# Expert gating at the end of an eight-core transformer block: the first group's last residual on GpSimd, ranks taken from the logits

## The chip, the cores and the metric

The kernel runs on all 8 cores of one Trainium2 chip. Every core runs the same program on one sequence of 256 tokens with 128 channels, and the cores exchange nothing. The metric is the device time in microseconds of the slowest core, median of several executions.

## The reference

The block computes four residual steps on x (8 sequences, 256 tokens, 128 channels), each a layer norm, a sublayer, and a layer norm of its result:

```python
x = x + _layernorm(_L0_attn_ref(_layernorm(x), ...))   # gated delta rule, 16 value heads
x = x + _layernorm(_L0_ffn_ref(_layernorm(x), ...))    # per-channel small MLPs
x = x + _layernorm(_L1_attn_ref(_layernorm(x), ...))   # causal attention, relative bias
x = x + _layernorm(_L1_ffn_ref(_layernorm(x), ...))    # mixture of 8 experts, top 2
```

Only the last step is touched:

```python
def _L1_ffn_ref(hidden_states, Wg, We, be):
    x = hidden_states.reshape(T, H)
    probs = jax.nn.softmax(x @ Wg, axis=-1)            # T x 8
    top_vals, top_idx = jax.lax.top_k(probs, 2)        # ties: the lower index first
    gates = top_vals / jnp.sum(top_vals, axis=-1, keepdims=True)
    expert_out = jnp.einsum('th,ehd->etd', x, We) + be[:, None, :]
    sel = expert_out[top_idx, tok, :]
    return jnp.sum(gates[..., None] * sel, axis=1)
```

## The kernel before

A core's 256 tokens are two groups of 128, one token to a partition. `x_res[:, g, :]` is the residual stream of group g. Every engine has its instructions in an order written out by hand; each instruction waits on semaphores for its operands. PSUM is eight banks, handed out in turn by the class `Banks`; `filled_at` and `used_at` name the semaphore value that says that a tile has been written or read out.

The layer norms that close a sublayer are folded into the residual: `x_res` is kept without their shift (mean times reciprocal deviation), which `add_shift` gathers per token in `shift[g]` and which is taken off at the very end.

In the mixture of experts, a group g goes through these functions:

- `moe_logits`, `moe_experts` (TensorE): 8 logits per token in one bank, and the outputs of all 8 experts in two more.
- `moe_top` (VectorE): L1557 takes the largest logit, L1558 writes logit minus that maximum to `prob[g]`.
- `moe_exp` (ScalarE, L1184): the exponential, in place in `prob[g]`.
- `moe_probs` (VectorE): only a wait for that exponential.
- `moe_ranks` (VectorE): L1568 differences of all pairs of the 8 `prob` values (64 columns), L1570 compares them with a table that breaks ties by index, L1571 sums to a rank, L1573 keeps the values with rank under 2, L1574, L1575 and L1576 divide them by their sum. The helper `step` makes each wait for the one before.
- `moe_gates`, `moe_shift` (TensorE L749, ScalarE L1188, TensorE L755): the gates turned, and their product with the expert biases, in the bank `be{g}`.
- `moe_mix` (VectorE, L1586 and L1589): eight scaled additions of expert outputs out of PSUM, even experts into `mixed[g][0]`, odd ones into `mixed[g][1]`.
- `moe_out` (VectorE): L1598 adds the bias product, L1601 adds the two halves, L112 and L114 give mean and variance. `run_root` (ScalarE L118, L120) gives the reciprocal deviation.
- `moe_add` (VectorE): L1608 takes `shift[g]` off `x_res`, L125 normalises `mixed[g][0]` into `delta[g]`, L1613 adds it to `x_res`. SyncE then stores the group to HBM at L852, group 0 first.

The order on VectorE at the end is: `moe_mix(0, ...)`, `moe_top(1)`, `moe_out(0)`, `moe_probs(1)`, `moe_ranks(1)`, `moe_add(0)`, `moe_mix(1, ...)`, `moe_out(1)`, `moe_add(1)`. On ScalarE it is `moe_exp(1)`, `run_root` of group 0, `moe_gates(1)`, `run_root` of group 1. GpSimd's last instruction is the masking of the attention bias at L949, which ends at 71 us.

Of the kernel before, what the change touches and what calls it, by code (L numbers as in the profile page):

```python
# [131 lines left out]
def sandwich(nc, ins, out):  # L132
    with ExitStack() as ctx:
# [96 lines left out]
                                     for n in ("prob", "rank", "chosen", "gates"))  # L230
        above = [sb(f"above{g}", [PART, EXPERTS, EXPERTS]) for g in range(2)]
        gatesT = [sb(f"gatesT{g}", [EXPERTS, PART]) for g in range(2)]
        mixed = [[sb(f"mixed{g}{i}", [PART, WIDTH]) for i in range(2)] for g in range(2)]

        norm_in, norm_delta, norm_f, norm_fo, norm_a, norm_ao, norm_m, norm_mo = (
# [23 lines left out]
        bias_masked = sem("bias_masked")  # L259
        a_normed, scored, exped, recips = sem("a_normed"), sem("scored"), sem("exped"), sem("recips")  # L260
        m_normed, gating, m_exped, mixing = sem("m_normed"), sem("gating"), sem("m_exped"), sem("mixing")
        stored = sem("stored")

        def half(h):
            return slice(h * BANK, (h + 1) * BANK)
# [57 lines left out]
        with nc.Block() as block:  # L323
# [494 lines left out]
            @block.sync  # L818
            def _(sp):

                sp.dma_start(x_res[:], ins["x"].rearrange("g p w -> p g w")).then_inc(in_x, 16)
                sp.dma_start(wqkv[:, KEYS:2 * KEYS], ins["wk0"]).then_inc(in_k, 16)
                sp.dma_start(small[:], ins["small"]).then_inc(in_small, 16)
                sp.dma_start(wba[:], ins["wba"]).then_inc(in_small, 16)
                sp.dma_start(dt_A[:], ins["dt_A"]).then_inc(in_small, 16)
                sp.dma_start(wqkv[:, 0:KEYS], ins["wq0"]).then_inc(in_q, 16)
                sp.dma_start(wqkv[:, 2 * KEYS:], ins["wv0"]).then_inc(in_v, 16)
                sp.dma_start(wv_taps.rearrange("p t c -> p (t c)"), ins["v_taps"].rearrange("t c -> (t c)").unsqueeze(0)
                             .to_broadcast([PART, TAPS * VALS])).then_inc(in_taps, 16)
                sp.dma_start(wz[:], ins["wz"]).then_inc(in_z, 16)  # L830
                for dst, name in ((ffn_cols, "ffn_cols"), (win_rep, "win_rep"), (w2_out, "wout_rep"), (b2_col, "b2"),
                                  (wout_raw, "ffn_wout"), (bout_row, "bout")):
                    sp.dma_start(dst[:], ins[name]).then_inc(in_ffn, 16)
                sp.dma_start(wout[:], ins["wout"]).then_inc(in_out, 16)
                for dst, name in ((wg, "wg"), (be_rows, "be")):
                    sp.dma_start(dst[:], ins[name]).then_inc(in_moe, 16)
                sp.dma_start(wp[:], ins["wp"]).then_inc(in_wp, 16)
                sp.dma_start(we[:], ins["we"]).then_inc(in_we, 16)

                sp.dma_start(bias[:], bass.AP(tensor=ins["distance_rows"].tensor, offset=PART - 1,  # L840
                                              ap=[[SPAN - 1, PART], [PART * SPAN, AHEADS], [1, TOKENS]])
                             ).then_inc(in_bias, 16)

                sp.wait_ge(*banks.filled_at("q1"))
                sp.wait_ge(v_scaled, TAPS)
                sp.wait_ge(*banks.filled_at("z3"))
                for dst, name in ((wq, "wq"), (wk, "wk"), (wv, "wv"), (bp_row, "bp")):
                    sp.dma_start(dst[:], ins[name]).then_inc(in_attn, 16)

                for g in range(2):  # L850
                    sp.wait_ge(res_moe, g + 1)
                    sp.dma_start(out[g * PART:(g + 1) * PART, :], x_res[:, g, :]).then_inc(stored, 16)  # L852
                sp.wait_ge(stored, 32)

            @block.gpsimd
            def _(pool):
# [86 lines left out]
                for C in (1, 2):  # L943
# [4 lines left out]
                pool.wait_ge(in_bias, 16)  # L948
                nc.gpsimd.affine_select(bias[:, :, PART:TOKENS], bias[:, :, PART:TOKENS], pattern=[[0, AHEADS], [-1, PART]],  # L949
                                        compare_op=ALU.is_ge, fill=MASKED, base=0, channel_multiplier=1).then_inc(bias_masked, 1)  # L950

            @block.scalar
            def _(act):
# [227 lines left out]

                def moe_exp(g):
                    act.wait_ge(*banks.used_at(f"logits{g}"))
                    nc.scalar.activation(prob[g][:], prob[g][:], ACT.Exp).then_inc(m_exped, 1)  # L1184

                def moe_gates(g):
                    act.wait_ge(*banks.filled_at(f"gT{g}"))
# [77 lines left out]
            def _(dve):  # L1265
# [288 lines left out]
                def moe_top(g):  # L1554
                    logits = banks.tile(f"logits{g}")[:, 0:EXPERTS]
                    dve.wait_ge(*banks.filled_at(f"logits{g}"))
                    step(nc.vector.tensor_reduce(row_max[g][:], logits, AX_X, ALU.max))  # L1557
                    nc.vector.tensor_scalar(prob[g][:], logits, row_max[g][:], None, ALU.subtract  # L1558
                                            ).then_inc(banks.used(f"logits{g}"), 1)

                def moe_probs(g):
                    dve.wait_ge(m_exped, g + 1)

                def moe_ranks(g):
                    square = [PART, EXPERTS, EXPERTS]
                    mine, other = prob[g][:].unsqueeze(2).to_broadcast(square), prob[g][:].unsqueeze(1).to_broadcast(square)

                    step(nc.vector.tensor_tensor(above[g][:], other, mine, ALU.subtract))  # L1568
                    dve.wait_ge(made, 8)
                    step(nc.vector.tensor_tensor(above[g][:], above[g][:], before[:], ALU.is_gt))  # L1570
                    step(nc.vector.tensor_reduce(rank[g][:], above[g][:], AX_X, ALU.add))  # L1571

                    step(nc.vector.scalar_tensor_tensor(chosen[g][:], rank[g][:], float(TOP), prob[g][:], ALU.is_lt, ALU.mult))  # L1573
                    step(nc.vector.tensor_reduce(row_sum[g][:], chosen[g][:], AX_X, ALU.add))  # L1574
                    step(nc.vector.reciprocal(row_sum[g][:], row_sum[g][:]))  # L1575
# [19 lines left out]
                def moe_out(g):  # L1595
# [3 lines left out]
                                            ).then_inc(banks.used(f"be{g}"), 1)  # L1599
                    dve.wait_ge(*banks.used_at(f"be{g}"))  # L1600
                    nc.vector.tensor_tensor(total[:], total[:], mixed[g][1][:], ALU.add).then_inc(delta_out, 1)  # L1601
                    dve.wait_ge(delta_out, 2 * g + 1)
                    norm_mo.run_moments(dve, g, total[:])

                def moe_add(g):
                    total = mixed[g][0]
                    dve.wait_ge(shifted, shifts[0])
                    nc.vector.tensor_scalar(x_res[:, g, :], x_res[:, g, :], shift[g][:], None, ALU.subtract).then_inc(shifted, 1)  # L1608
                    shifts[0] += 1
                    dve.wait_ge(shifted, shifts[0])  # L1610
                    norm_mo.run_output(dve, g, delta[g][:], total[:]).then_inc(delta_out, 1)
                    dve.wait_ge(delta_out, 2 * g + 2)
                    nc.vector.tensor_tensor(x_res[:, g, :], x_res[:, g, :], delta[g][:], ALU.add).then_inc(res_moe, 1)  # L1613

                add_moments(norm_delta, 1, "delta1")
# [35 lines left out]
                finish(1, 7)  # L1651
                moe_top(0)
                normalise(1, 0)
                moe_probs(0)
                moe_ranks(0)
                normalise(1, 1)
                add_moments(norm_ao, 1, "attn1")
                add_output(norm_ao, 1, "attn1", res_attn)
# [3 lines left out]
                moe_mix(0, 0, 2, 4)  # L1662
                moe_mix(0, 1, 4, 8)
                moe_top(1)
                moe_out(0)
                moe_probs(1)
                moe_ranks(1)
                moe_add(0)
                moe_mix(1, 0, 0, 4)
                moe_mix(1, 1, 4, 8)  # L1670
                moe_out(1)
# [66 lines left out]
```

## Time and profile before

| what | value |
| --- | --- |
| median of 3 executions | 170.17 us (169.99 to 170.24) |
| the profiled execution's own time | 170.14 us |
| its span, core 6, the slowest | 168.1 us |
| spans of the other cores | 166.7 to 167.5 us |
| VectorE busy | 99.2 us, 59% |
| TensorE busy (matmul) | 126.0 us, 75% |
| ScalarE busy | 88.0 us, 52% |
| GpSimd busy | 43.6 us, 26%, all of it in the first 71 us |

Busy time is added up over the whole span, whose stages are limited by different engines. The instructions in order of time, for the last 12 us, and the chain of work that ended last say more about the end than these shares. In the rows, PE is TensorE, DVE is VectorE, ACT is ScalarE, POOL is GpSimd and SPq is the DMA queue of SyncE. The device time lies 2.0 us above the span of core 6.

### The profile page before, as it was taken

How to read it: one execution, taken by the hardware profiler on the slowest of the kernel's cores; microseconds unless marked ns; L12 is line 12 of the kernel's file. 1: busy time of each engine (PE TensorE's matmuls, PEld its weight loads, DVE VectorE, ACT ScalarE, POOL GpSimd, SP SyncE). 2: the span in 40 equal slices, each digit the busy share in tenths (PEclk: the TensorE clock that was granted, in tenths of full speed). 3: DMA queues.
4: the chain of work that ended last, by engine and by line, in shares of the span. 5: the costliest groups of instructions: out<-in, count | busy, mean ns of one | idle time of the engine just before them, and what ended most of it. 6: DMA issues, size and time to landing. Idle time of an engine off the chain costs nothing.

```text
span 168.1 us, 4313 instructions; the slowest of 8 cores (166.7 to 168.1 us)
## 1 busy us (share of the span) xinstructions
PE 126.0 (75%) x1714; PEld 95.5 (57%) x1714; DVE 99.2 (59%) x296; ACT 88.0 (52%) x267; POOL 43.6 (26%) x40
## 2 busy tenths in 40 slices
PE   0680683999919999999538968978998969996610
PEld 0460631533505689888417966947977958973200
DVE  3278698999999422457941161376355354616883
ACT  3355459996303785234742638189616968422201
POOL 7100549999930993700000000000000000000000
PEclk9998579999995799999995799999999999999985
DMA  4999999904600000000000000000000000000000
GB/s 93 150 323 266 327 298 292 297 16 142 236 0 4 4 4 4 0 4 4 0 0 4 0 0 2 4 2 0 4 0 0 0 4 2 0 0 0 0 20 16
DMA packets 5415, 10.59 MB, mean 63 GB/s; under 512 B 1098, under 2 KB 3732, under 8 KB 5268
## 3 DMA queue, kind: packets, MB, share of 16 engines
q1 hardware_dynamic: 5396, 10.32, 20.8%
q8 instruction: 14, 0.23, 0.5%
q14 instruction: 5, 0.04, 0.1%
HBM read 10.19 MB, written 0.13 MB: 61 GB/s over the span
## 4 chain that ended last, share of the span: by engine, by line
PE 38%; DVE 16%; POOL 12%; ACT 11%; issue 6%; DVEq 0%; POOLq 0%
PE psum L515 7%; PE psum L707 6%; POOL M_tiles L894 5%; POOL yk_yq L903 4%; PE psum L659 4%; ACT yk_yq L1166 3%; PE psum L725 2%; PE psum L642 2%; PE psum L534 2%; PE psum L630 2%; DVE mixed L1589 2%; PE psum L499 2%; DVE yk_yq L1527 2%; PE psum L683 2%; PE psum L694 1%
## 5 line engine op out<-in xcount | busy, mean ns | idle before, releaser
L426 PE MATMUL psum<-M_tiles,xnT_pad 128*64 128x512 f32 x64 | 16.8, 642 | 3.3 <-POOL M_tiles L894 3.3
L1166 ACT ACTIVATE yk_yq<-yk_yq,least 128x128 f32<-128x128 f32 (+1 forms) x32 | 14.2, 446 | 4.6 <-DVEq L1533 4.5
L1527 DVE CUSTOM_DVE_ANT_0 yk_yq<-psum,BK 128x128 f32<-128x128 f32 (+1 forms) x32 | 10.2, 355 | 5.0 <-PE psum L683 2.7
L1360 DVE TENSOR_TENSOR psum<-psum,D 128x31 f32<-128x31 f32 (+15 forms) x31 | 10.8, 349 | 1.1
L707 PE MATMUL psum<-D,T_tiles 128*128 128x64 f32 x96 | 11.2, 274 | 0.0
L1356 DVE TENSOR_TENSOR D<-D,psum 128x31 f32<-128x31 f32 (+15 forms) x31 | 10.5, 338 | 1.1
L707 PEld LDWEIGHTS psum<-D,T_tiles 128*128 128x128 f32 x96 | 11.0, 192 | 0.0
L426 PEld LDWEIGHTS psum<-M_tiles,xnT_pad 128*64 128x64 f32 x64 | 4.2, 144 | 9.6 <-issue 8.6
L894 POOL TENSOR_TENSOR M_tiles<-M_tiles,wqkv 128x1024 f32<-128x1024 f32 x4 | 9.3, 2377 | 0.3 <-POOLq L888 0.3
L515 PE MATMUL psum<-V,D 64*64 64x64 f32 x256 | 9.1, 220 | 0.0
L659 PE MATMUL psum<-xnT_pad,wqkv 128*128 128x128 f32 x64 | 8.2, 280 | 1.2 <-ACT xnT_pad L961 1.2
L961 ACT ACTIVATE M_tiles<-psum 128x512 f32<-128x512 f32 x7 | 4.0, 591 | 9.4 <-PE psum L534 5.7
L515 PEld LDWEIGHTS psum<-V,D 64*64 64x64 f32 x256 | 8.2, 135 | 1.2 <-issue 1.0
L694 PE MATMUL psum<-ident,yk_yq 128*128 128x128 f32 x48 | 7.0, 276 | 2.0 <-ACT yk_yq L1166 2.0
L392 PE MATMUL psum<-yk_yq 64*32 64x64 f32 x128 | 3.9, 310 | 6.2 <-ACT yk_yq L1000 6.2
L659 PEld LDWEIGHTS psum<-xnT_pad,wqkv 128*128 128x128 f32 x64 | 7.5, 192 | 1.7 <-ACT xnT_pad L961 1.5
L683 PE MATMUL psum<-D 64*128 64x128 f32 x96 | 7.0, 285 | 1.0 <-DVE D L1508 1.0
L1175 ACT ACTIVATE T_tiles<-psum 128x256 f32<-128x256 f32 (+1 forms) x16 | 7.2, 477 | 0.5 <-PE psum L694 0.5
L1508 DVE COPY D<-psum 128x512 f32<-128x512 f32 x6 | 4.1, 690 | 5.6 <-PE psum L659 5.3
L683 PEld LDWEIGHTS psum<-D 64*128 64x128 f32 x96 | 5.8, 187 | 2.7 <-DVE D L1508 1.3
L694 PEld LDWEIGHTS psum<-ident,yk_yq 128*128 128x128 f32 x48 | 5.4, 143 | 3.3 <-issue 3.2
L1146 ACT ACTIVATE T_tiles<-psum,ffn_shift,ffn_cols 128x128 f32<-128x128 f32 x16 | 6.0, 462 | 2.4 <-PE psum L630 2.4
(225 smaller groups left out, 304.2 us busy)
## 6 DMA issues: line engine op xcount, KB each, us to landing
M_tiles<-in_v_taps SPq DMA_DIRECT2D x1, 2048.0 KB, 12.6
BK<-in_distance_rows SPq DMA_DIRECT2D x1, 2048.0 KB, 21.2
wqkv<-in_wv SPq DMA_DIRECT2D x1, 512.0 KB, 7.0
wz<-in_wz SPq DMA_DIRECT2D x1, 512.0 KB, 14.0
win_rep<-in_win_rep SPq DMA_DIRECT2D x1, 512.0 KB
w_out<-in_wout_rep SPq DMA_DIRECT2D x1, 512.0 KB
wout<-in_wout SPq DMA_DIRECT2D x1, 512.0 KB, 16.5
BK<-in_wp SPq DMA_DIRECT2D x1, 512.0 KB, 15.2
```

The costliest lines, as they stand in the source:

```text
L426: last = nc.tensor.matmul(banks.tile(f"v{C}")[side(s), :], xnT_pad[:, C * SP + tap:(C + 1) * SP + tap], by_half(wv_taps[:, tap, :], s), st ...
L515: last = nc.tensor.matmul(ps(s)[:, own(n, r)], weights(s, n, r), right[side(s), own(n, r)], start=first and (n, r) == OWN_ORDER[0], stop=l ...
L659: last = nc.tensor.matmul(ps[:, j * PART:(j + 1) * PART], w[:, c:c + PART], axT[g][:], start=True, stop=True)
L683: last = nc.tensor.matmul(banks.tile(f"s{g}{i}")[:, c:c + PART], qT[g][at, tile, :], kT[b][at, tile, :], start=True, stop=True)
L694: last = nc.tensor.transpose(ps[:, e * TOKENS + b * PART:e * TOKENS + (b + 1) * PART], probs[j % AHEAD][:, e, c], ident[:])
L707: last = nc.tensor.matmul(ps[:, head(n)], PT[:, m, b * PART:(b + 1) * PART], AV[b][:].rearrange("p j n -> p (j n)")[:, head(m)], start=(b ...
L894: nc.gpsimd.tensor_tensor(wv_taps[:, tap, :], wv_taps[:, tap, :], wqkv[:, 2 * KEYS:], ALU.mult).then_inc(v_scaled, 1)
L1166: last = nc.scalar.activation(piece, piece, ACT.Exp, scale=-1.0, bias=least[j % AHEAD][:, e:e + 1], accum_out=sums[g][:, pair(j).start + 2 ...
L1175: nc.scalar.activation(PT[:, pair(j), cols], banks.tile(f"P{g}{j}")[:] .rearrange("p (e n) -> p e n", e=2)[:, :, cols], ACT.Copy).then_inc ...
L1356: nc.vector.tensor_tensor(part, B_ch[:, r, r + 1:CH].unsqueeze(1).to_broadcast(size), T_ch[:, 0:r + 1, r].unsqueeze(2).to_broadcast(size), ...
L1360: nc.vector.tensor_tensor(below, below, part, ALU.subtract).then_inc(T_steps, 1)
L1527: last = nc.vector.tensor_tensor_reduce(probs[j % AHEAD][:, e, 0:cols], banks.tile(name)[:, e * TOKENS:e * TOKENS + cols], bias[:, pair(j) ...
```

## The change

Two things are done. First, `moe_top` writes its difference to a new tile `lead[g]`; the exponential reads `lead[g]` and writes `prob[g]`. `moe_ranks` now ranks `lead` and waits for no exponential; the four steps from "rank under 2" on are a VectorE function of their own, `moe_gates`, which waits for the exponential. The exponential grows with its argument, so that the ranks come out by the same rule. For group 1 the ranks stand ahead of `moe_out(0)` and the gates behind it. Second, `moe_add(0)` is gone from VectorE: its three instructions are at the end of GpSimd's program, with a semaphore `first_out` that counts them and on which SyncE waits before it stores group 0.

```diff
+        lead = [sb(f"lead{g}", [PART, EXPERTS]) for g in range(2)]
...
                 for g in range(2):
-                    sp.wait_ge(res_moe, g + 1)
+                    sp.wait_ge(*((first_out, 3), (res_moe, 1))[g])
                     sp.dma_start(out[g * PART:(g + 1) * PART, :], x_res[:, g, :]).then_inc(stored, 16)
...
+                pool.wait_ge(shifted, 5)
+                pool.wait_ge(m_normed, 1)
+                nc.gpsimd.tensor_scalar(x_res[:, 0, :], x_res[:, 0, :], shift[0][:], None, ALU.subtract).then_inc(first_out, 1)
+                pool.wait_ge(delta_out, 1)
+                pool.wait_ge(norm_mo.moments, 2)
+                pool.wait_ge(norm_mo.roots, 2)
+                nc.gpsimd.tensor_scalar(delta[0][:], mixed[0][0][:], norm_mo.mv[0][:, 0:1], norm_mo.rstd[0][:], ALU.subtract, ALU.mult
+                                        ).then_inc(first_out, 1)
+                pool.wait_ge(first_out, 2)
+                nc.gpsimd.tensor_tensor(x_res[:, 0, :], x_res[:, 0, :], delta[0][:], ALU.add).then_inc(first_out, 1)
...
                 def moe_exp(g):
                     act.wait_ge(*banks.used_at(f"logits{g}"))
-                    nc.scalar.activation(prob[g][:], prob[g][:], ACT.Exp).then_inc(m_exped, 1)
+                    nc.scalar.activation(prob[g][:], lead[g][:], ACT.Exp).then_inc(m_exped, 1)
...
-                    nc.vector.tensor_scalar(prob[g][:], logits, row_max[g][:], None, ALU.subtract
+                    nc.vector.tensor_scalar(lead[g][:], logits, row_max[g][:], None, ALU.subtract
                                             ).then_inc(banks.used(f"logits{g}"), 1)
-
-                def moe_probs(g):
-                    dve.wait_ge(m_exped, g + 1)
 
                 def moe_ranks(g):
                     square = [PART, EXPERTS, EXPERTS]
-                    mine, other = prob[g][:].unsqueeze(2).to_broadcast(square), prob[g][:].unsqueeze(1).to_broadcast(square)
-
+                    mine, other = lead[g][:].unsqueeze(2).to_broadcast(square), lead[g][:].unsqueeze(1).to_broadcast(square)
+
+                    dve.wait_ge(*banks.used_at(f"logits{g}"))
                     step(nc.vector.tensor_tensor(above[g][:], other, mine, ALU.subtract))
                     dve.wait_ge(made, 8)
                     step(nc.vector.tensor_tensor(above[g][:], above[g][:], before[:], ALU.is_gt))
                     step(nc.vector.tensor_reduce(rank[g][:], above[g][:], AX_X, ALU.add))
 
+                def moe_gates(g):
+                    dve.wait_ge(m_exped, g + 1)
                     step(nc.vector.scalar_tensor_tensor(chosen[g][:], rank[g][:], float(TOP), prob[g][:], ALU.is_lt, ALU.mult))
...
                 moe_top(0)
                 normalise(1, 0)
-                moe_probs(0)
                 moe_ranks(0)
+                moe_gates(0)
...
                 moe_top(1)
+                moe_ranks(1)
                 moe_out(0)
-                moe_probs(1)
-                moe_ranks(1)
-                moe_add(0)
+                moe_gates(1)
                 moe_mix(1, 0, 0, 4)
```

The waits on `delta_out` inside `moe_out` and `moe_add` are renumbered to fit.

The lines of the new kernel are numbered 13 to 15 higher in this part. On VectorE, in the order behind the experts of group 0, the kernel before has, from the subtraction of the maximum of group 1 on:

```order
L1558 TENSOR_SCALAR prob<-psum,row_max 128x8
L1598 TENSOR_TENSOR mixed<-mixed,psum 128x128
L1601 TENSOR_TENSOR mixed<-mixed 128x128
L112 BN_STATS n_moe_out_stats<-mixed 128x6
L114 BN_AGGR n_moe_out_mv<-n_moe_out_stats 128x2
L1568 TENSOR_TENSOR above<-prob 128x64
L1570 TENSOR_TENSOR above<-above,before 128x64
L1571 TENSOR_REDUCE rank<-above 128x8
L1573 SCALAR_TENSOR_TENSOR chosen<-rank,prob 128x8
```

and the changed kernel, in the same place:

```order
L1571 TENSOR_SCALAR lead<-psum,row_max 128x8
L1579 TENSOR_TENSOR above<-lead 128x64
L1581 TENSOR_TENSOR above<-above,before 128x64
L1582 TENSOR_REDUCE rank<-above 128x8
L1611 TENSOR_TENSOR mixed<-mixed,psum 128x128
L1614 TENSOR_TENSOR mixed<-mixed 128x128
L112 BN_STATS n_moe_out_stats<-mixed 128x6
L114 BN_AGGR n_moe_out_mv<-n_moe_out_stats 128x2
L1586 SCALAR_TENSOR_TENSOR chosen<-rank,prob 128x8
```

The three ranking steps moved ahead of the sum of group 0; nothing was added or taken out there. A little later on VectorE, between the gates of group 1 (`gates`) and its mixing, the kernel before has:

```order
L1575 RECIPROCAL row_sum<-row_sum 128x1
L1576 TENSOR_SCALAR gates<-chosen,row_sum 128x8
L1608 TENSOR_SCALAR x_res<-x_res,shift 128x128
L125 TENSOR_SCALAR delta<-mixed,n_moe_out_mv,n_moe_out_rstd 128x128
L1613 TENSOR_TENSOR x_res<-x_res,delta 128x128
L1586 TENSOR_SCALAR mixed<-psum,gates 128x128 x2
```

and the changed kernel:

```order
L1587 TENSOR_REDUCE row_sum<-chosen 128x1
L1588 RECIPROCAL row_sum<-row_sum 128x1
L1589 TENSOR_SCALAR gates<-chosen,row_sum 128x8
L1599 TENSOR_SCALAR mixed<-psum,gates 128x128 x2
L1602 SCALAR_TENSOR_TENSOR mixed<-psum,gates,mixed 128x128 x6
```

The three instructions of `moe_add(0)` are gone from between them. They stand at the end of GpSimd's program, behind the masking of the bias, here with what each waits for:

```order
L934 TENSOR_TENSOR M_tiles<-T_tiles,span_decay 128x512 [waits state]
L950 AFFINE_SELECT BK<-BK 128x16x128 [waits in_bias]
L956 TENSOR_SCALAR x_res<-x_res,shift 128x128 [waits m_normed,shifted]
L960 TENSOR_SCALAR delta<-mixed,n_moe_out_mv,n_moe_out_rstd 128x128 [waits n_moe_out_roots,n_moe_out_moments,delta_out]
L963 TENSOR_TENSOR x_res<-x_res,delta 128x128 [waits first_group_out]
```

L956, L960 and L963 are the new ones; before, the masking was the last.

## Rows read from the trace of the kernel before

**Rows 1.** The chain that ended last: start us, length us, engine, tile, line.

```profile
138.71 0.35 DVE xn L125
...
160.43 0.36 DVE delta L125
161.10 0.52 DVE mixed L1586 x2
```

**Rows 2.** Instructions in order of time, DVE, 157 to 162 us: start, length, engine, line.

```profile
157.29 0.23 DVE L1558 TENSOR_SCALAR prob<-psum,row_max 128x8 f32<-128x8 f32 x1
157.44 0.28 DVE L1598 TENSOR_TENSOR mixed<-mixed,psum 128x128 f32<-128x128 f32 x1
...
158.40 0.18 DVE L114 BATCH_NORM_AGGREGATE n_moe_out_mv<-n_moe_out_stats 128x2 f32<-128x6 f32 x1
158.50 0.19 DVE L1568 TENSOR_TENSOR above<-prob 128x64 f32<-128x64 f32 x1
158.73 0.22 DVE L1570 TENSOR_TENSOR above<-above,before 128x64 f32<-128x64 f32 x1
158.99 0.22 DVE L1571 TENSOR_REDUCE rank<-above 128x8 f32<-128x64 f32 x1
159.24 0.17 DVE L1573 SCALAR_TENSOR_TENSOR chosen<-rank,prob 128x8 f32<-128x8 f32 x1
...
159.84 0.23 DVE L1576 TENSOR_SCALAR gates<-chosen,row_sum 128x8 f32<-128x8 f32 x1
160.10 0.29 DVE L1608 TENSOR_SCALAR x_res<-x_res,shift 128x128 f32<-128x128 f32 x1
160.43 0.35 DVE L125 TENSOR_SCALAR delta<-mixed,n_moe_out_mv,n_moe_out_rstd 128x128 f32<-128x128 f32 x1
160.81 0.29 DVE L1613 TENSOR_TENSOR x_res<-x_res,delta 128x128 f32<-128x128 f32 x1
161.01 0.60 DVE L1586 TENSOR_SCALAR mixed<-psum,gates 128x128 f32<-128x128 f32 x2
```

**Rows 3.** Instructions in order of time, ACT, PE and DVE, 157 to 164 us.

```profile
157.56 0.21 ACT L1184 ACTIVATE prob<-prob 128x8 f32<-128x8 f32 x1 [1.77 <-DVE prob L1558]
158.95 0.20 ACT L120 ACTIVATE n_moe_out_rstd<-n_moe_out_rstd 128x1 f32<-128x1 f32 x1
161.04 0.45 PE L755 MATMUL psum<-be_rows,gatesT 8*128 8x128 f32 x2 [0.45 <-ACT gatesT L1188]
163.62 0.29 DVE L1598 TENSOR_TENSOR mixed<-mixed,psum 128x128 f32<-128x128 f32 x1
```

**Rows 4.** The stores of the result: the issue, and issue to landing by line.

```profile
166.18 0.34 SPq L852 DMA_DIRECT2D result<-x_res  x1
...
result<-x_res SPq DMA_DIRECT2D x2, 64.0 KB, 1.9
```

**Rows 5.** Instructions in order of time, POOL, and DVE beside it, 20 to 65 us.

```profile
20.89 0.36 POOL L882 TENSOR_SCALAR tail_first<-edges,of_chunk 128x32 f32<-128x32 f32 x1
...
54.37 1.28 DVE L1375 SCALAR_TENSOR_TENSOR T_tiles<-chunk_tiles,of_chunk,T_tiles 128x1024 f32<-128x1024 f32 x1
...
54.48 2.29 POOL L940 TENSOR_TENSOR D<-T_tiles,chunk_tiles 128x512 f32<-128x512 f32 x1 [6.61 <-DVE chunk_tiles L1372]
...
57.54 0.48 DVE L1386 SCALAR_TENSOR_TENSOR D<-psum,of_chunk,D 128x256 f32<-128x256 f32 x1 [1.49 <-ACT D L1076]
...
57.97 1.27 POOL L940 TENSOR_TENSOR D<-T_tiles,chunk_tiles 128x512 f32<-128x512 f32 x1
...
64.17 0.48 DVE L1386 SCALAR_TENSOR_TENSOR D<-psum,of_chunk,D 128x256 f32<-128x256 f32 x1
```

**Rows 6.** Instructions in order of time, DVE, ACT and PE, 139 to 144 us.

```profile
139.31 0.42 DVE L1527 CUSTOM_DVE_ANT_0 yk_yq<-psum,BK 128x256 f32<-128x256 f32 x1
...
142.76 0.26 ACT L961 ACTIVATE xnT_pad<-psum 128x128 f32<-128x128 f32 x1
...
143.13 0.36 PE L736 MATMUL psum<-wg,xnT_pad 128*128 128x8 f32 x2
```

More of the change, by code:

```diff
@@ L261, in sandwich @@
         m_normed, gating, m_exped, mixing = sem("m_normed"), sem("gating"), sem("m_exped"), sem("mixing")
-        stored = sem("stored")
+        first_out, stored = sem("first_group_out"), sem("stored")
         def half(h):
@@ L1601, in moe_out @@
                     nc.vector.tensor_tensor(total[:], total[:], mixed[g][1][:], ALU.add).then_inc(delta_out, 1)
-                    dve.wait_ge(delta_out, 2 * g + 1)
+                    dve.wait_ge(delta_out, g + 1)
                     norm_mo.run_moments(dve, g, total[:])
@@ L1611, in moe_add @@
                     norm_mo.run_output(dve, g, delta[g][:], total[:]).then_inc(delta_out, 1)
-                    dve.wait_ge(delta_out, 2 * g + 2)
+                    dve.wait_ge(delta_out, 3)
                     nc.vector.tensor_tensor(x_res[:, g, :], x_res[:, g, :], delta[g][:], ALU.add).then_inc(res_moe, 1)
```

## The prediction

> **What bounds the kernel now.** I read the chain of work that ended last first, since the shares of busy time say nothing about the end. The chain [rows 1] runs over VectorE from the normalisation of group 0 (L125 at 160.43) straight into the mixing of group 1 (L1586, shown there from 161.10, where the one before has ended; it was started at 161.01 by the view in order of time). The reader is to see that work of the first group, which is finished but for its store, stands on the path of the second. Then I read VectorE in order of time [rows 2]. Between 157.29 and 161.01 there is no gap: every instruction starts as soon as its predecessor on the same engine lets it, about 0.03 us after its end where it needs its result (L1576: 159.84 and 0.23 long, the next at 160.10), and before its end where it does not (L1598 starts 0.15 after L1558, which is 0.23 long). So in this stretch the time is the sum of VectorE's instructions, and what leaves VectorE shortens it one for one, unless something else is late then. After 161.01 the same holds for mixing, sum, normalisation and store of group 1: the last store is issued at 166.18 and takes 1.9 us [rows 4], which with 168.1 closes the span. All eight cores run the same program with the same end, so the slowest core gains what the others gain.
>
> **The change, part by part.** I count from the start of L1558 (157.29) to the start of group 1's mixing (161.01), 3.72 us before [rows 2].
>
> *Taken out of VectorE:* L1608, L125 and L1613, from 160.10 to 161.01: 0.91 us less. This is measured start to start, so the overlap of L1613 with the mixing behind it is in it. The step from the gates to whatever follows stays: the mixing needs them, as `step` made L1608 wait for them, 0.26.
>
> *Ranks moved ahead:* the work is the same, but the pairs that overlap change. L1598 used to slip in behind L1558 after 0.15, because it needs nothing of it. Now the first ranking step follows, and needs the difference: 0.23 long and 0.03 behind it, 0.26, so 0.11 more. In the old place the first ranking step (L1568) started 0.10 after L114 and was followed after 0.23. In the new one it starts behind a result that it waits for; its neighbour of the same 64 columns (L1570) is 0.22 long and followed after 0.26, so 0.03 more. The 0.10 behind L114 isn't lost, as L1573 now stands there and needs nothing of L114 either. L1571 to its successor stays at 0.25, for L1598 waits by `step` where L1573 did. Extra waits of one instruction on two semaphores cost nothing by the rows: L1570 waits for two (its own order, and the table) and starts 0.23 after the one before, L1573 for one and starts after 0.25.
>
> *The sum:* 0.91 less, 0.11 and 0.03 more, 0.77 us less. VectorE then takes 2.95 us over this stretch, and the mixing of group 1 starts at 160.24.
>
> *The exponential:* it is free. It ran at 157.56 for 0.21 [rows 3] and still starts behind L1558. The step that now waits for it (L1573's successor in the new kernel) comes at about 159.38, 1.6 us later. It wasn't waited for before either, since the sum of group 0 covered it; moving the ranks saves no wait at all. For group 0 the order of VectorE's instructions doesn't change.
>
> *What is late next:* the sum of group 0 comes later. By the steps above L1598 starts at 157.29 + 0.26 + 0.26 + 0.26 + 0.25, which is 158.32 instead of 157.44, 0.88 later, and so do its moments and ScalarE's root (L120, before at 158.95). Nobody on VectorE waits for that root now; GpSimd does. The root ends at about 160.03, and behind it on ScalarE stands the copy of the turned gates of group 1, which leads to L755. L755 ended at 161.49 [rows 3], 1.65 us behind the start of the gates. The gates now start at about 159.98, so the bias product is there at 161.63. L1598 of group 1 came 2.61 us after the mixing began, now at 162.85. It has 1.2 us to spare.
>
> *GpSimd's three instructions.* None of this size stands in the trace. From below there is the tensor_scalar of 32 columns, 0.36; from above the sum of two tiles with 512 columns, 1.27 [rows 5]. I take 0.5 for each, nearer to the small one, since 128 columns are a fifth of the way from 32 to 512. The first, L956, needs only `shift` and the normalised group 0 and can run at 139.05, as soon as L125 has ended [rows 1]. The other two start behind the root, at 160.1, and end at about 161.2, at the latest at 160.1 plus twice 1.27, which is 162.7. SyncE waits for them ahead of the second store in its queue, which isn't due before 166.18 minus 0.77, 165.41 [rows 4]. So it is off the path with 2.7 us to spare in the worst case, and 4 us in mine.
>
> *Does GpSimd slow VectorE down beside it?* The rows show both cases. With two operands in SBUF on VectorE, one of the two engines stood still: L940 took 2.29 us when it was started 0.11 behind L1375, and 1.27 otherwise [rows 5]. It was GpSimd, the one that came second, that waited, for about what was left of L1375's 1.28. With one operand in PSUM nothing is seen: L1386 (PSUM, a scalar per token, and a tile in SBUF) took 0.48 in the middle of GpSimd's work at 57.54, and 0.48 at 64.17, when GpSimd was idle. The mixing (L1586, L1589) has exactly this form, and so has L1527 at 139.31 [rows 6], beside which L956 will run. I take nothing for both. What remains is the gates' own last step, of 8 columns all in SBUF, which ends just where GpSimd's L960 begins; that is the first rival.
>
> The sum: the profiled execution's 170.14 less 0.77 is 169.37. It lies 0.03 under the median of 170.17, so the forecast is 169.4 us.
>
> **The rivals.** *First: L960 gets ahead of the gates.* In the new order the last four gate steps start 0.10 behind L114, and the last of them another 0.60 later (L1573 at 159.24, L1576 at 159.84), so 0.70 behind the start of L114. The root ends 0.75 behind it (158.40 to 159.15) [rows 2, 3], and GpSimd has to be woken. VectorE is 0.05 us and that wake-up ahead. Should GpSimd win after all, the gates wait for L960, by its bounds 0.36 to 1.27; with 0.5 the time is 169.9, with the ends 169.8 to 170.7. For it speaks how thin the lead is, against it that a tie goes to the gates. The Trainium skill (SBUF — State Buffer, "Who interferes with whom") says that VectorE and GpSimd share a pair of ports as an exclusive lock that whoever issues first holds for a whole instruction, that a tensor_scalar from SBUF to SBUF may take it, and that one with at most one operand in SBUF outside the two-port modes doesn't. With that rule GpSimd's 2.29 us agree, and this rival is what it would do here if the order tipped. I give it 8 in 100.
>
> *Second: slower.* The mixing is held up by GpSimd in spite of L1386, because L960 and L963 take turns with it. Both would then be served in full before the mixing goes on: twice 0.36 to twice 1.27, 0.7 to 2.5 us, and the time would be 170.1 to 171.9, with 0.8 for each 171.0. It decides against the change from 0.77 us of holding up on. Against it stand L1386's two equal lengths. 4 in 100.
>
> *Third: L956 disturbs the attention at 139 us.* L1527 is a custom instruction, and no such one ran beside GpSimd in this trace. ScalarE is busy without a gap behind it, up to the copy at 142.76, which ends at 143.02, and TensorE wants it at 143.13 [rows 6]. So nearly all of a delay there passes through: at 0.3 to 0.5 us the time would be 169.7 to 169.9. 6 in 100.
>
> *Fourth: the change doesn't bring what it takes out.* VectorE gets through sooner, and something that I count as covered ends last: the bias product (1.2 us to spare) or the root. Or the first 157 us of a newly built program run a few tenths differently; the three executions lie 0.25 apart. The time would be 169.9 to 170.3. 9 in 100.
>
> **How the numbers follow.** The forecast has 73 in 100, with its own range 169.1 to 169.65: lower if the new order lets one more pair overlap, by 0.1 to 0.2, higher by the spread of the executions. A measurement of this kernel can tell about 0.2%, 0.34 us, from no change, so faster begins under 169.83. The forecast is under it, and so is most of the third rival and a part of the first: 0.80. The fourth and most of the first are within it: 0.15. The rest is slower: 0.05. The range of 169.1 to 169.95 takes in the forecast, the third rival and the first at its likely price, and leaves out some 15 in 100.
>
> **What would show each step.** VectorE in order of time behind `lead`: the first ranking step after 0.26, the sum of group 0 after 1.03, and the first instruction of the mixing 2.95 us behind the subtraction, with no gap. A gap ahead of the gates' last step, beside L960, would be the first rival; a mixing that takes more than 2.61 us up to the bias sum would be the second. A longer L1527 beside L956, or a copy on ScalarE later against its neighbours, would be the third; a gap ahead of the bias sum of group 1 the fourth. The first store should be issued at about 161.3, and the last one 0.77 sooner, with 1.9 us behind it as before. The prediction is wrong if the mixing starts later than 3.4 us behind the subtraction, or if GpSimd's last instruction ends after 165.4.

## The result and the profile after

| | before | after |
| --- | --- | --- |
| median, same chip | 170.24 us (6 executions) | 169.30 us (6 executions) |
| ratio, after to before | | 0.9942, 95% interval 0.9926 to 0.9957 |
| profiled execution's own time | 170.14 us | 169.17 us |
| its span, core 6 | 168.1 us | 167.4 us |
| subtraction of the maximum to mixing of group 1 | 3.72 us | 2.94 us |

The change makes the kernel 0.6% faster, 0.99 us by the ratio (0.73 to 1.26), where 0.77 were forecast. One execution before and two after ran in a slower state, 8 to 12 us longer with a lower TensorE clock on at least one core; the medians of the table contain them, every ratio here leaves such executions out, and rows are shown only from cores that kept their usual clock.

VectorE in order of time after the change, core 6, from the largest logit of group 1 to the mixing; it answers to [rows 2] (`lead` is now written at L1571, the ranks are L1579 to L1582, the sum of group 0 is L1611 to L114, the gates L1586 to L1589, the mixing L1599 and L1602):

```profile
157.39 0.23 DVE L1571 TENSOR_SCALAR lead<-psum,row_max 128x8 f32<-128x8 f32 x1
...
157.65 0.22 DVE L1579 TENSOR_TENSOR above<-lead 128x64 f32<-128x64 f32 x1
157.91 0.23 DVE L1581 TENSOR_TENSOR above<-above,before 128x64 f32<-128x64 f32 x1
...
158.17 0.22 DVE L1582 TENSOR_REDUCE rank<-above 128x8 f32<-128x64 f32 x1
158.43 0.29 DVE L1611 TENSOR_TENSOR mixed<-mixed,psum 128x128 f32<-128x128 f32 x1
...
159.40 0.18 DVE L114 BATCH_NORM_AGGREGATE n_moe_out_mv<-n_moe_out_stats 128x2 f32<-128x6 f32 x1
159.50 0.13 DVE L1586 SCALAR_TENSOR_TENSOR chosen<-rank,prob 128x8 f32<-128x8 f32 x1
...
160.06 0.23 DVE L1589 TENSOR_SCALAR gates<-chosen,row_sum 128x8 f32<-128x8 f32 x1
160.33 0.61 DVE L1599 TENSOR_SCALAR mixed<-psum,gates 128x128 f32<-128x128 f32 x2
```

The reader is to see that there is still no gap, that the first ranking step starts 0.26 behind the subtraction and the sum of group 0 1.04, and that the mixing begins 2.94 us behind it. The other engines, and the sum of group 1 on VectorE, in order of time (they answer to [rows 3] and, with the store, to [rows 4]):

```profile
159.94 0.20 ACT L120 ACTIVATE n_moe_out_rstd<-n_moe_out_rstd 128x1 f32<-128x1 f32 x1
...
160.35 0.80 POOL L960 TENSOR_SCALAR delta<-mixed,n_moe_out_mv,n_moe_out_rstd 128x128 f32<-128x128 f32 x1 [20.43 <-ACT n_moe_out_rstd L120]
...
161.23 0.45 POOL L963 TENSOR_TENSOR x_res<-x_res,delta 128x128 f32<-128x128 f32 x1
...
161.27 0.45 PE L756 MATMUL psum<-be_rows,gatesT 8*128 8x128 f32 x2 [0.45 <-ACT gatesT L1201]
...
161.71 4.14 SPq L853 DMA_DIRECT2D result<-x_res  x2
162.95 0.29 DVE L1611 TENSOR_TENSOR mixed<-mixed,psum 128x128 f32<-128x128 f32 x1
...
165.18 0.29 DVE L1628 TENSOR_TENSOR x_res<-x_res,delta 128x128 f32<-128x128 f32 x1
```

The row of SyncE joins both stores: it runs from the issue of the first at 161.71 to the end of the issue of the second, 0.35 us long, at 165.85. L956, at 139 us, has this row:

```profile
139.31 0.61 POOL L956 TENSOR_SCALAR x_res<-x_res,shift 128x128 f32<-128x128 f32 x1 [68.44 <-DVE xn L125]
```

The chain that ended last now goes from group 0's variance over the gates straight into the mixing of group 1, with no `delta` between gates and mixing, where [rows 1] had L125:

```profile
159.07 0.30 DVE n_moe_out_stats L112
...
160.06 0.24 DVE gates L1589
160.33 0.61 DVE mixed L1599 x2
160.94 0.53 DVE mixed L1602 x2
...
161.67 1.14 DVE mixed L1602 x4
```

The last addition starts at 165.18 instead of 165.86. That is 0.68 and not 0.78 sooner, because this execution reached the subtraction 0.10 later than the one before did: 157.39 against 157.29.

### The profile page after: what moved, and what is told of

Its sections match the earlier page's. It is cut to its first block, busy times and chain, and to the rows that moved or that the text cites. A ratio compares the mean times of both kernels' runs of the same rounds, so it can differ in the third digit from the quotient of the medians.

```text
span 167.4 us, 4316 instructions; the slowest of 8 cores (166.0 to 167.4 us)
## 1 busy us (share of the span) xinstructions
PE 130.0 (78%) x1714; PEld 96.7 (58%) x1714; DVE 98.7 (59%) x293; ACT 88.2 (53%) x267; POOL 45.5 (27%) x43
## 4 chain that ended last, share of the span: by engine, by line
PE 38%; DVE 15%; POOL 12%; ACT 11%; issue 6%; DVEq 0%; POOLq 0%
PE psum L516 7%; PE psum L708 6%; POOL M_tiles L895 5%; POOL yk_yq L904 4%; PE psum L660 4%; ACT yk_yq L1179 3%; PE psum L726 2%; PE psum L643 2%; PE psum L535 2%; PE psum L631 2%; DVE mixed L1602 2%; PE psum L500 2%; DVE yk_yq L1540 2%; PE psum L684 2%; PE psum L610 2%
## 5 line engine op out<-in xcount | busy, mean ns | idle before, releaser
L956 POOL TENSOR_SCALAR x_res<-x_res,shift 128x128 f32<-128x128 f32 x1 | 0.6, 609 | 68.4 <-DVE xn L125 68.4
```

## The experiments

Each kernel was compared with the kernel before on the same chip.

### The two halves of the change

**Ranks first only.** The residual of group 0 goes back to VectorE and its three instructions leave GpSimd's program; the new order stays.

```diff
...
                 moe_out(0)
                 moe_gates(1)
+                moe_add(0)
                 moe_mix(1, 0, 0, 4)
```

> Half of the change: the ranks come from the logits and stand ahead of the sum of group 0, but the last residual of group 0 stays on VectorE, between the gates and the mixing of group 1. My theory (the end is the sum of VectorE's instructions) expects 0.14 us more than before, as only the overlap behind the subtraction is lost: subtraction to mixing 3.86 us instead of 3.72, ratio to before 1.0008. The rival, that taking the ranks off the exponential is what gained, expects a ratio under 0.997.

Measured: ratio 1.000 (0.9985 to 1.0014). VectorE in order of time, core 0, from the subtraction to the mixing:

```profile
156.35 0.22 DVE L1561 TENSOR_SCALAR lead<-psum,row_max 128x8 f32<-128x8 f32 x1
156.61 0.22 DVE L1569 TENSOR_TENSOR above<-lead 128x64 f32<-128x64 f32 x1
...
160.20 0.60 DVE L1589 TENSOR_SCALAR mixed<-psum,gates 128x128 f32<-128x128 f32 x2
```

From subtraction to mixing it is 3.85 us. That is 0.91 us more than with the whole change, just what was taken out of VectorE. The new order of the ranks alone gains nothing, and costs VectorE 0.13 us in the trace, which the timing can't tell from nothing. The rival falls.

**The residual on GpSimd only.** The sum of group 0 stands ahead of the ranks again.

```diff
-                moe_ranks(1)
                 moe_out(0)
+                moe_ranks(1)
                 moe_gates(1)
```

> The other half: the last residual of group 0 is on GpSimd, but the sum of group 0 stands ahead of the ranks of group 1, as before. If GpSimd and VectorE don't disturb each other, VectorE loses 0.91 us: subtraction to mixing 2.81 us, ratio 0.9947, a little better than the whole change. If they share something exclusively, GpSimd's L960 (0.80 us, started some 0.95 behind the variance) now lies over the gates' last steps, whose tiles are all in SBUF: one of them waits for it, subtraction to mixing is 3.0 to 3.3 us, and the ratio is 0.996 to 0.998.

Measured: ratio 0.9944 (0.9931 to 0.9956), the same as the whole change. The rows, core 1, in order of time:

```profile
157.45 0.23 DVE L1571 TENSOR_SCALAR lead<-psum,row_max 128x8 f32<-128x8 f32 x1
...
159.51 0.79 POOL L960 TENSOR_SCALAR delta<-mixed,n_moe_out_mv,n_moe_out_rstd 128x128 f32<-128x128 f32 x1 [19.53 <-ACT n_moe_out_rstd L120]
...
159.99 0.33 DVE L1589 TENSOR_SCALAR gates<-chosen,row_sum 128x8 f32<-128x8 f32 x1
160.36 0.61 DVE L1599 TENSOR_SCALAR mixed<-psum,gates 128x128 f32<-128x128 f32 x2
```

Subtraction to mixing is 2.91 us, between the 2.81 and the 3.0 to 3.3 of the two expectations. VectorE does lose 0.91 us of work, but the last gate step, all in SBUF, takes 0.33 (0.34 on core 6) instead of 0.23 us on all eight cores, and ends at 160.32, where L960 has ended at 160.30. So the collision that I feared is real, and costs 0.10 us. The two gate steps ahead of it, a sum over the columns and a reciprocal with one input each, also ran beside L960 and kept their 0.16 and 0.17 us. The new order of the ranks avoids the collision, and gives away 0.13 us for that. Both orders come out alike.

### The exponential

The ranks are taken from the exponential again and wait for it, at their new place.

```diff
-                    mine, other = lead[g][:].unsqueeze(2).to_broadcast(square), lead[g][:].unsqueeze(1).to_broadcast(square)
+                    mine, other = prob[g][:].unsqueeze(2).to_broadcast(square), prob[g][:].unsqueeze(1).to_broadcast(square)
...
-                    dve.wait_ge(*banks.used_at(f"logits{g}"))
+                    dve.wait_ge(m_exped, g + 1)
```

> The whole change, but the ranks are taken from the exponentials and wait for them, ahead of the sum of group 0. My theory expects VectorE to stand still for ScalarE's exponential: the first ranking step starts 0.55 to 0.6 us behind the subtraction instead of 0.26, subtraction to mixing 3.25 us instead of 2.94, ratio 0.996. If the source of the ranks doesn't matter, it is 2.94 and 0.994.

Measured: ratio 0.9974 (0.9954 to 0.9995). VectorE in order of time, core 3:

```profile
157.50 0.22 DVE L1571 TENSOR_SCALAR lead<-psum,row_max 128x8 f32<-128x8 f32 x1
158.00 0.23 DVE L1579 TENSOR_TENSOR above<-prob 128x64 f32<-128x64 f32 x1 [0.28 <-ACT prob L1197]
...
160.67 0.61 DVE L1599 TENSOR_SCALAR mixed<-psum,gates 128x128 f32<-128x128 f32 x2
```

The first ranking step waits 0.28 us and starts after 0.50, the mixing after 3.17. I had expected 0.55 to 0.6 and 3.25, so 0.05 to 0.10 too much. The logits as the source of the ranks are thus needed only because the ranks stand first: in the order of before the sum of group 0 covered the exponential.

### GpSimd beside VectorE

**Busy at 139 us.** Five more instructions behind L956.

```diff
...
+                for i in range(5):
+                    nc.gpsimd.tensor_scalar(spare[i][:], xn[:, 0, :], shift[0][:], None, ALU.subtract)
```

> The whole change, and five more GpSimd instructions of L956's form right behind it, into tiles that nobody reads, so that GpSimd is busy from 139.3 to about 142.5 beside the last score instructions of the attention. My theory (an instruction with an operand in PSUM doesn't wait for GpSimd) expects each custom instruction to keep its 0.42 us, the same distances on ScalarE up to the copy of the normalised group 0, and the time of the change. The rival expects some of them 0.1 to 0.6 us longer and the rest of the program later by as much.

Measured: ratio 0.992 (0.9884 to 0.9955). Core 6, in order of time; the custom instruction is L1543 here:

```profile
139.16 2.92 POOL L959 TENSOR_SCALAR spare<-xn,shift 128x128 f32<-128x128 f32 x5
...
139.34 0.42 DVE L1543 CUSTOM_DVE_ANT_0 yk_yq<-psum,BK 128x256 f32<-128x256 f32 x1 [0.25 <-DVE least L1543]
...
139.69 0.42 DVE L1543 CUSTOM_DVE_ANT_0 yk_yq<-psum,BK 128x256 f32<-128x256 f32 x1
```

Both keep their 0.42 us in the middle of GpSimd's work, and ScalarE gets no later against its neighbours: from its activation at 139.18 to the copy of the normalised group 0 at 142.12 it takes 2.94 us, and between the same two took 2.93 in the kernel before (139.83 to 142.76). The third rival falls.

**Busy to the end, short instructions.** Four more of L960's form behind L963.

```diff
...
+                for i in range(4):
+                    nc.gpsimd.tensor_scalar(spare[i][:], mixed[0][0][:], norm_mo.mv[0][:, 0:1], norm_mo.rstd[0][:], ALU.subtract, ALU.mult)
```

> The whole change, and four more GpSimd instructions of L960's form behind its last one, into tiles that nobody reads (0.88 us each, so busy until about 165.2). If VectorE never waits for GpSimd, the time is that of the change (ratio 0.994). If it waits for it with two operands in SBUF, or in tensor_scalar from SBUF to SBUF, the mixing (PSUM) stays at 2.62 us, and each of the last instructions on VectorE (the sum of the halves, the shift, the normalisation, the last addition) waits for the rest of one of them: 0.5 to 1.5 us more than the change, ratio 0.997 to 1.003.

Measured: ratio 0.9939 (0.9911 to 0.9967). Core 6, in order of time: the four instructions together, then from the third and the fourth on by themselves, and three of VectorE's last with all their tensors in SBUF (the sum of the halves, the shift, the normalisation):

```profile
162.51 3.27 POOL L966 TENSOR_SCALAR spare<-mixed,n_moe_out_mv,n_moe_out_rstd 128x128 f32<-128x128 f32 x4
...
164.05 1.73 POOL L966 TENSOR_SCALAR spare<-mixed,n_moe_out_mv,n_moe_out_rstd 128x128 f32<-128x128 f32 x2
...
164.11 0.29 DVE L1617 TENSOR_TENSOR mixed<-mixed 128x128 f32<-128x128 f32 x1
...
164.86 0.26 DVE L1626 TENSOR_SCALAR x_res<-x_res,shift 128x128 f32<-128x128 f32 x1
...
164.97 0.81 POOL L966 TENSOR_SCALAR spare<-mixed,n_moe_out_mv,n_moe_out_rstd 128x128 f32<-128x128 f32 x1
...
165.64 0.35 DVE L125 TENSOR_SCALAR delta<-mixed,n_moe_out_mv,n_moe_out_rstd 128x128 f32<-128x128 f32 x1 [0.52 <-ACT n_moe_out_rstd L120]
```

None of them is longer than before beyond 0.01 us, and the ratio is that of the change within its interval. I had expected waits here if an SBUF instruction of VectorE waits for whatever GpSimd is doing, and there were none. But the rows show how the instructions met, and it was alike on all eight cores. The sum of the halves started 0.06 us behind GpSimd's third instruction, and it was that one that grew, to 0.93 us against 0.79 for the shortest. The shift started 0.11 us ahead of the fourth, which took 0.81. The normalisation started 0.67 us into the fourth, with 0.14 left of it. So neither the sum nor the shift started in the middle of a GpSimd instruction, and this kernel doesn't show that short ones leave VectorE room; hence the next one.

**Busy to the end, long sums.** Two sums of 1024 columns in place of the four.

```diff
...
+                for i in range(2):
+                    nc.gpsimd.tensor_tensor(spare[i][:], BK_tile[:, 0:1024], BK_tile[:, 1024:2048], ALU.add)
```

> The whole change, and behind GpSimd's last instruction two sums of two SBUF tiles with 1024 columns (some 2.4 us each, as the tap products early in the program), read by nobody: GpSimd is busy from about 161.7 to 166.4. If a VectorE instruction with two operands in SBUF, or a tensor_scalar from SBUF to SBUF, waits for a GpSimd instruction that is reading, VectorE's sum of the halves (163.3) stands until about 164.1 and its last two until 166.4: 1.0 to 2.0 us more than the change, ratio 0.999 to 1.006, and the mixing keeps its 2.62 us. If it was GpSimd's own timing that kept VectorE free before, nothing moves: ratio 0.994.

Measured: ratio 1.0036 (1.0009 to 1.0062). Core 6, in order of time:

```profile
161.63 4.69 POOL L966 TENSOR_TENSOR spare<-BK 128x1024 f32<-128x1024 f32 x2
161.66 1.13 DVE L1605 SCALAR_TENSOR_TENSOR mixed<-psum,gates,mixed 128x128 f32<-128x128 f32 x4 [0.21 <-DVE mixed L1605]
...
163.26 0.86 DVE L1617 TENSOR_TENSOR mixed<-mixed 128x128 f32<-128x128 f32 x1
...
163.93 2.39 POOL L966 TENSOR_TENSOR spare<-BK 128x1024 f32<-128x1024 f32 x1
...
164.16 0.30 DVE L112 BATCH_NORM_STATS2 n_moe_out_stats<-mixed 128x6 f32<-128x128 f32 x1
...
164.59 1.82 DVE L1626 TENSOR_SCALAR x_res<-x_res,shift 128x128 f32<-128x128 f32 x1
...
166.44 0.35 DVE L125 TENSOR_SCALAR delta<-mixed,n_moe_out_mv,n_moe_out_rstd 128x128 f32<-128x128 f32 x1
```

Now VectorE waits. The sum of the halves takes 0.86 us instead of 0.29, the shift 1.82 instead of 0.25, and it ends at 166.41, where GpSimd's second sum has ended (161.63 + 4.69 = 166.32). The sum of the halves ends at 164.12, just behind the start of GpSimd's second sum at 163.93. The four scaled additions out of PSUM keep their 1.13 us, and so does L112 its 0.30, though its tiles are in SBUF: it has one input. By the ratios, the kernel is 1.6 us slower than the change. The Trainium skill (SBUF — State Buffer, "Who interferes with whom") describes a pair of ports, shared by VectorE and GpSimd, that one of the two engines holds for a whole instruction while the other waits; VectorE needs it with two inputs in SBUF, or where a tensor_scalar between SBUF tiles runs in a mode that uses both of its pairs, and otherwise not with at most one input in SBUF. This run agrees with it: the sum of the halves (two inputs) and the shift (a tensor_scalar) waited, the additions out of PSUM and L112 didn't. Length and kind of GpSimd's instruction changed together between the two kernels, but neither is needed to explain why this one waited and the other didn't: here VectorE's instructions started 1.63 and 0.66 us into a sum of GpSimd, there beside the start of an instruction. A short instruction of GpSimd held VectorE too, where one of VectorE's started 0.48 us into it (the gate step above). That the meeting point alone decides was not tested by a kernel of its own.

### Versions beyond the change

**Interleaved.** The stretch bound by VectorE is a chain of results, each needed by the next instruction. Two such chains, ranks and sum, can be written alternately.

```diff
+                def ranks_and_out(g, h):
...
+                    nc.vector.tensor_tensor(total[:], total[:], banks.tile(f"be{h}")[:, 0:WIDTH], ALU.add
+                                            ).then_inc(banks.used(f"be{h}"), 1)
+                    dve.wait_ge(*banks.used_at(f"logits{g}"))
+                    issued(nc.vector.tensor_tensor(above[g][:], other, mine, ALU.subtract))
+                    dve.wait_ge(*banks.used_at(f"be{h}"))
+                    nc.vector.tensor_tensor(total[:], total[:], mixed[h][1][:], ALU.add).then_inc(delta_out, 1)
+                    dve.wait_ge(gating, steps[0])
+                    issued(nc.vector.tensor_tensor(above[g][:], above[g][:], before[:], ALU.is_gt))
+                    dve.wait_ge(delta_out, h + 1)
+                    nc.vector.bn_stats(norm_mo.stats[h][:], total[:]).then_inc(norm_mo.moments, 1)
+                    dve.wait_ge(gating, steps[0])
+                    issued(nc.vector.tensor_reduce(rank[g][:], above[g][:], AX_X, ALU.add))
+                    dve.wait_ge(norm_mo.moments, 2 * h + 1)
+                    nc.vector.bn_aggr(norm_mo.mv[h][:], norm_mo.stats[h][:]).then_inc(norm_mo.moments, 1)
...
                 moe_top(1)
-                moe_ranks(1)
-                moe_out(0)
+                ranks_and_out(1, 0)
                 moe_gates(1)
```

> The whole change, with VectorE's three ranking steps of group 1 and the four steps of group 0's sum written alternately, so that no instruction waits for the one right ahead of it. The same instructions. If what costs is the distance between dependent instructions (0.03 behind the end, against 0.09 ahead of the end for independent ones), each of seven borders saves 0.11: subtraction to mixing about 2.15 us instead of 2.94, and a ratio of 0.989 to 0.990. If the engine starts one instruction after the other at its own pace whatever they need, it stays at 2.94 and 0.994.

Measured: ratio 0.9869 (0.9835 to 0.9903); the change itself, in the same series, gave this:

> The change as it is, to have it beside the others on one chip: ratio 0.994 to 0.9955, mixing 2.94 us behind the subtraction.

Its ratio was 0.9928 (0.9895 to 0.996). VectorE of the interleaved kernel in order of time, core 6:

```profile
157.21 0.23 DVE L1571 TENSOR_SCALAR lead<-psum,row_max 128x8 f32<-128x8 f32 x1
157.35 0.28 DVE L1639 TENSOR_TENSOR mixed<-mixed,psum 128x128 f32<-128x128 f32 x1
...
157.54 0.22 DVE L1642 TENSOR_TENSOR above<-lead 128x64 f32<-128x64 f32 x1
157.68 0.28 DVE L1644 TENSOR_TENSOR mixed<-mixed 128x128 f32<-128x128 f32 x1
157.88 0.22 DVE L1646 TENSOR_TENSOR above<-above,before 128x64 f32<-128x64 f32 x1
...
159.32 0.61 DVE L1599 TENSOR_SCALAR mixed<-psum,gates 128x128 f32<-128x128 f32 x2
```

Each starts before its predecessor has ended (0.14 behind an instruction of 0.22, 0.20 behind one of 0.28). Subtraction to mixing is 2.11 us: 0.83 less, with the same instructions, and within 0.01 on all eight cores. The intervals of the two ratios overlap by a little, so the trace and not the timing carries this figure.

**Later release.** In the mixing, the semaphore for the first bank is raised behind the sixth addition instead of ahead of the fifth; on top of the interleaving, and alone.

```diff
-                    if last_of == 4 * i + 4:
-                        dve.wait_ge(mixing, done + 4 * i + 4)
-                        dve.sem_inc(banks.used(f"e{g}{i}"))
+                        if e == 5:
+                            dve.wait_ge(mixing, done + 4)
+                            dve.sem_inc(banks.used(f"e{g}0"))
+                    if last_of == 8:
+                        dve.wait_ge(mixing, done + 8)
+                        dve.sem_inc(banks.used(f"e{g}1"))
```

> As the interleaved kernel, and in the mixing the semaphore that frees the first bank of expert outputs is raised one scaled addition later, when its reads have long ended. The mixing of each group shows 0.21 us of idle VectorE ahead of the fifth addition. If the wait for the fourth addition with the bare semaphore increment behind it makes this, each group saves 0.15 to 0.21 us: ratio 0.987, mixing 2.4 us instead of 2.62. If it is the first read of another bank, nothing changes against the interleaved kernel.

> The change with the later release of the first bank alone, without the interleaving. If the two savings are independent, each group's mixing is 0.31 us shorter as in the kernel with both, the subtraction to mixing stays at 2.94, and the time is 0.6 us under the change: ratio 0.990 to 0.991. If the earlier mixing of group 0 only waits elsewhere, it is 0.3 us: 0.992 to 0.993.

> The kernel with the interleaving and the later release, once more for a narrower interval: 0.77 from the change, 0.83 from the interleaving and 0.6 from the release make 2.2 us, ratio 0.986 to 0.988.

Measured: both together 0.9852 (0.9793 to 0.991) and, again, 0.9854 (0.9838 to 0.9869); alone 0.9906 (0.9891 to 0.9921). VectorE of the kernel with the later release alone, core 1, in order of time:

```profile
160.05 0.61 DVE L1599 TENSOR_SCALAR mixed<-psum,gates 128x128 f32<-128x128 f32 x2
160.57 1.63 DVE L1602 SCALAR_TENSOR_TENSOR mixed<-psum,gates,mixed 128x128 f32<-128x128 f32 x6
162.35 0.29 DVE L1614 TENSOR_TENSOR mixed<-mixed,psum 128x128 f32<-128x128 f32 x1
```

The six additions now stand in one run, where those of the change fall into two and four with 0.21 us of idle between. The mixing takes 2.30 us up to the sum instead of 2.61, 0.31 per group: the idle and the overlap of two independent additions. The fifth addition still is the first to read the other bank, so that wasn't the cause of the idle. In the kernel with both, the trace has both savings in full (2.11 and 2.30 us). The ratios fit independent savings: 0.9942 for the change, less 0.0049 for the 0.83 us and 0.0036 for the release, is 0.9857, and 0.9854 was measured. The kernel with both is 1.5% faster than before, and the fastest of this study.

## Why the prediction was right, and where it missed

- **The bound.** Right. What left VectorE shortened the stretch one for one: 2.94 us against the 3.85 of the kernel with the ranks moved but the residual still on VectorE, which gained nothing (ratio 1.000).
- **The sum.** 2.95 us were forecast for the stretch, 2.94 measured. The lost overlap behind the subtraction is 0.11 as forecast (0.26 against 0.15), and the step behind the first ranking step 0.26. That the total is met to 0.01 is in part luck: from the first gate step (L1586) to the last (L1589) it takes 0.56 us where 0.60 were read from the old order, and the other steps together 0.03 more than forecast.
- **The whole time.** 0.77 us less were forecast; the ratio says 0.99 and its interval reaches down to 0.73. The trace shows 0.78 in the stretch and nothing else on VectorE behind it that got shorter, so the other 0.2 isn't explained, and isn't told from the scatter of executions either. In the two profiled executions, 0.7 of the 0.97 us lie in the span of core 6 and the rest outside it.
- **The exponential.** Right: VectorE waits for it neither before nor after. It is waited for only if the ranks stand first and are taken from it (0.28 us).
- **What is late next.** Right: the bias product ended at 161.72 and the sum of group 1 began at 162.95, 1.2 us later. The root ended 0.74 behind the start of L114, where 0.75 was read.
- **GpSimd's price.** Missed in size, with no effect: 0.5 us for each was taken, and L956 took 0.61, L960 0.80, L963 0.45. L960 starts 0.21 behind the end of the root. The store of group 0 was issued at 161.71, not 161.3, still some 3.8 us ahead of the second one at 165.50.
- **The first rival** had its mechanism right and its size wrong. GpSimd starts 0.21 behind the root, so L960 began 0.06 us after the gates had ended and met nothing. Where it comes first, as with the order of before, the gates take 0.10 us longer and not the 0.36 to 1.27 of a whole instruction: by then L960 is 0.48 into its 0.79, and the gate step ends 0.02 behind it.
- **The second rival** fell: the mixing took 2.62 us beside L960 and L963, against 2.61, and its additions kept their length beside the long sums too. It would have been true of a VectorE instruction that needs two tensors in SBUF, or of a tensor_scalar between SBUF tiles, started in the middle of GpSimd's. The prediction says that the mixing has exactly the form of L1386; that holds for its additions (L1589 before the change), while its first step (L1586) reads one tensor only, from PSUM.
- **The third** fell (0.42 us for each custom instruction), and so did the **fourth**: the stretch gained what was taken out of it.

## What to carry to other kernels

Where one engine runs without a gap at the end, count its instructions start to start, and move away what the last result doesn't need; an order that merely changes what stands beside what gains nothing by itself. On such an engine look next at the borders between instructions: two chains written alternately took 0.83 us off 2.94 without removing anything, and a bare semaphore increment moved behind independent work 0.31 us per group. Work on GpSimd beside VectorE cost nothing here where VectorE's instructions had a tensor in PSUM or only one input. Check each sum of two SBUF tensors and each tensor_scalar between SBUF tiles, and at what point of GpSimd's instruction it starts; that GpSimd's instruction is short doesn't protect it.

## What the runs showed that was not expected

- Whether GpSimd and VectorE collide went with where the two instructions met, and not with the length of GpSimd's. Started in the middle of a 1024-column sum, VectorE's shift took 1.82 us instead of 0.25; started 0.48 us into a tensor_scalar of 128 columns, the 8-column gate step took 0.33 instead of 0.23; started 0.06 us behind such a tensor_scalar or 0.11 ahead of it, VectorE's sum and shift took nothing more.
- In [rows 5] GpSimd was the one that waited, for an instruction of VectorE that had started 0.11 us before it. With the long sums, GpSimd had started first and VectorE waited. So whoever is second waits, but the starts in the rows don't settle a near tie: where VectorE's sum started 0.06 us behind GpSimd's instruction, GpSimd's grew by 0.14 us.
- A wait for the addition just issued, followed by a semaphore increment that belongs to no instruction, costs 0.21 us of idle and the overlap behind it, though nobody else is waited for. Between the ranking steps a wait for the instruction just issued, without such an increment, leaves 0.03 us.
